# Cross-attention in a two-layer decoder: softmax row totals from interleaved ones in the weighing products

## What was changed

The tile of values is filled with ones, and the values of a head are written to every second column, so that the weighing product gives, in the 32 rows of a head, 16 rows of weighted sums and between them 16 rows that each hold the row total. Four blocks of 112 columns (one for each quad) replace two. ScalarE copies the four blocks to SBUF; four transfers per batch, strided by two over the partitions, sort them into a tile of sums and a tile of totals, both in the order of channels. VectorE inverts the totals (128 x 224 elements, where it was 112 x 16), and GpSimd multiplies. The accumulator of the exponential, the transpose of the totals, the products that spread them, and their copies go. The value bias is no longer added to the sums: it is multiplied by the output weights once, ahead of the batches, and joins the output bias. ScalarE now copies the transposed probabilities of every second head, VectorE those of the others. The heads are taken in order.

```diff
-            total = k.sb(c2, "xattn_total", [L, 2, NHEAD])
             pt = k.sb(c2, "xattn_pt", [KC, PT_RING, CK, L])
-            recip = k.sb(c2, "xattn_recip", [NHEAD, L])
-            spread = k.sb(c2, "xattn_spread", [P, DH * L])
-            o_sb = k.sb(c2, "xattn_o_sb", [P, 2, DH * L])
+            o_sb = view(g.region_small, 0, [P, 2, QUADS, L])
+            value_sum, power_sum = view(g.region_small, 2 * QUADS * L, [P, 2, DH, L]), view(g.region_small, 2 * (QUADS + DH) * L, [P, 2, DH, L])
...
-            bo_ps = o_ps[:, 0, 2 * DH * L:2 * DH * L + 1]
+            bias_ps = o_ps[:, 0, QUADS * L:QUADS * L + 2 + DH]
...
-            def head(n):
-
-                return n // (2 * QUAD) * 2 * QUAD + n % QUAD * 2 + n // QUAD % 2
-
             def copies(b, n):
 
 
-                if n % QUAD == QUAD - 1:
-                    return pt_ready[1], QUADS * b + n // QUAD + 1
-                return pt_ready[0], (NHEAD - QUADS) * b + n // QUAD * (QUAD - 1) + n % QUAD + 1
-
-            def sums(s, m):
-                return o_ps[:, s, m * L:(m + 1) * L]
-
-            def recip_by_head(s):
-                return o_ps[0:NHEAD, s, DH * L:(DH + 1) * L]
-
-            def recip_by_channel(s):
-                return o_ps[:, s, DH * L:2 * DH * L]
+                return pt_ready[n % 2], NHEAD // 2 * b + n // 2 + 1
+
+            def sums(s, r):
+                return o_ps[:, s, r * L:(r + 1) * L]
...
+                def move_sums(b, s):
+
+                    sp.wait_ge(o_copied, b + 1)
+                    wait(sp, o_scaled, b - 1)
+                    after_wait(sp, g)
+                    for e, to in enumerate((value_sum, power_sum)):
+                        for n in range(2):
+                            sp.dma_start(to[n * HALF:(n + 1) * HALF, s], o_sb[e::2, s, n::2]).then_inc(o_moved[s], 16)
...
+                    if b > 0:
+                        move_sums(b - 1, (b - 1) % 2)
...
+                for b in range(B - 3, B):
+                    move_sums(b, b % 2)
...
+                def scale_sums(b, s):
+
+                    pool.wait_ge(inverted, b + 1)
+                    pool.tensor_tensor(merged[:, :, chunk(b, L)], value_sum[:, s], power_sum[:, s], ALU.mult).then_inc(o_scaled, 1)
+
+                pool.memset(v[:], 1.0).then_inc(v_filled, 1)
...
+                    if b > 0:
+                        scale_sums(b - 1, (b - 1) % 2)
+                for b in range(B - 3, B):
+                    scale_sums(b, b % 2)
...
+                        wait(pe, o_copied, b - 1)
...
-                            mm = pe.matmul(sums(s, r // 2)[rows], v[:, s, c, head(n)], pt[:, n % PT_RING, c], start=(r % 2 == 0 and c == 0), stop=(r % 2 == 1 and c == CK - 1),
+                            mm = pe.matmul(sums(s, r)[rows], v[:, s, c, n], pt[:, n % PT_RING, c], start=(c == 0), stop=(c == CK - 1),
                                            tile_position=(0, i * 2 * HD), skip_group_check=True)
                     mm.then_inc(pv_done, 1)
-
-                def turn_recip(b, s):
-                    pe.wait_ge(inverted, b + 1)
-                    pe.transpose(recip_by_head(s), total[:, s], g.ident[0:L, 0:L]).then_inc(r_turned, 1)
-
-                def spread_recip(b, s):
-                    pe.wait_ge(r_copied, b + 1)
-                    for m in range(DH):
-                        mm = pe.matmul(recip_by_channel(s)[:, m * L:(m + 1) * L], own_rows[:, m * P:(m + 1) * P], recip[:], start=True, stop=True)
-                    mm.then_inc(r_ready, 1)
...
-                        if h == 3 and precedes(b):
-                            turn_recip(b - 1, 1 - s)
-                        if h == 5 and precedes(b):
-                            spread_recip(b - 1, 1 - s)
...
-                    mm = pe.matmul(bo_ps, g.mean_w[:], bo[:, m:m + 1], start=(m == 0), stop=(m == DH - 1))
+                    pe.matmul(bias_ps[:, 0:1], g.mean_w[:], bo[:, m:m + 1], start=(m == 0), stop=(m == DH - 1))
+                for m in range(DH):
+                    for c in range(DH):
+                        pe.matmul(bias_ps[:, 2 + m:3 + m], w_o[:, c, m * P:(m + 1) * P], bv[:, c:c + 1], start=(c == 0), stop=(c == DH - 1))
+                pe.wait_ge(bv_weighed, 1)
+                for m in range(DH):
+                    pe.matmul(bias_ps[:, 1:2], g.mean_w[:], bo[:, m:m + 1], start=(m == 0), stop=False)
+                for c in range(DH):
+                    mm = pe.matmul(bias_ps[:, 1:2], g.ones[:], bv_mean[:, c:c + 1], start=False, stop=(c == DH - 1))
                 mm.then_inc(bo_summed, 1)
...
                 def invert(b, s):
-                    dve.wait_ge(p_ready, NHEAD * (b + 1))
-                    dve.reciprocal(total[:, s], total[:, s]).then_inc(inverted, 1)
-
-                def scale_sums(b, s):
-
-                    dve.wait_ge(pv_done, QUADS * (b + 1))
-                    dve.wait_ge(r_spread, b + 1)
-
-
-                    dve.tensor_tensor(o_sb[:, s], o_ps[:, s, 0:DH * L], spread[:], ALU.mult).then_inc(o_scaled, 1)
+
+                    dve.wait_ge(o_moved[s], 16 * 4 * (b // 2 + 1))
+                    dve.reciprocal(power_sum[:, s], power_sum[:, s]).then_inc(inverted, 1)
 
                 def batch(b, s):
                     for h in range(NHEAD):
                         ahead(b, s, h + 3, bias_scores)
-                        if (h + 1) % QUAD != QUAD - 1:
+                        if (h + 1) % 2 == 0:
                             ahead(b, s, h + 1, copy_probs)
-                        if h == 2 and precedes(b):
+                        if h == 12 and precedes(b):
                             invert(b - 1, 1 - s)
-                        if h == 7 and precedes(b):
-                            scale_sums(b - 1, 1 - s)
...
-                dve.tensor_scalar(bo_centred[:], bo, bo_mean[:, 0:1], None, ALU.subtract)
+                for m in range(DH):
+                    dve.scalar_tensor_tensor(bo_centred[:, m:m + 1], bo[:, m:m + 1], bo_mean[:, 0:1], bias_ps[:, 2 + m:3 + m], ALU.subtract, ALU.add)
...
-                    to = v[:, s, c].rearrange("p (n e) d -> p n e d", e=2)
-                    src = value_ps(c).rearrange("p (n e d) -> p n e d", e=2, d=HD)
-                    for e in range(2):
-                        last = act.activation(to[:, :, e, e * HD:(e + 1) * HD], src[:, :, e], ACT.Copy)
-                    last.then_inc(v_read, 1)
+                    act.activation(v[:, s, c, :, 0::2], value_ps(c).rearrange("p (h d) -> p h d", d=HD), ACT.Copy).then_inc(v_read, 1)
...
                 def exponentiate(b, s, h):
-                    if h == 0:
-
-                        wait(act, r_turned, b - 1)
-
                     wait(act, t_ready, NHEAD * b + h + 1 - RING)
                     act.wait_ge(biased, NHEAD * b + h + 1)
-                    act.activation(prob[:, h % RING], sm[:, h % RING], ACT.Exp, bias=least[:, s, head(h):head(h) + 1], scale=-1.0, accum_out=total[:, s, head(h):head(h) + 1]).then_inc(p_ready, 1)
+                    act.activation(prob[:, h % RING], sm[:, h % RING], ACT.Exp, bias=least[:, s, h:h + 1], scale=-1.0).then_inc(p_ready, 1)
...
-                def copy_recip(b, s):
-                    act.wait_ge(r_turned, b + 1)
-                    act.activation(recip[:], recip_by_head(s), ACT.Copy).then_inc(r_copied, 1)
-
-                def copy_spread(b, s):
-                    act.wait_ge(r_ready, b + 1)
-                    act.activation(spread[:], recip_by_channel(s), ACT.Copy).then_inc(r_spread, 1)
-
-                def store_sums(b, s):
-                    act.wait_ge(o_scaled, b + 1)
-                    for m in range(DH):
-                        last = act.activation(merged[:, m, chunk(b, L)], o_sb[:, s, m * L:(m + 1) * L], ACT.Identity, bias=bv[:, m:m + 1])
-                    last.then_inc(o_stored, 1)
+                def copy_sums(b, s):
+                    act.wait_ge(pv_done, QUADS * (b + 1))
+                    wait(act, o_moved[s], 16 * 4 * (b // 2))
+                    act.activation(o_sb[:, s], o_ps[:, s, 0:QUADS * L].rearrange("p (r l) -> p r l", l=L), ACT.Copy).then_inc(o_copied, 1)
 
                 def cast_first(n):
                     if n == 0:
@@ -1842,14 +1818,10 @@
                         ahead(b, s, h + 3, exponentiate)
                         if b < NCH - 1 and h in CAST_QUERIES_AT:
                             cast_queries(OTHERS + 1 + b, CAST_QUERIES_AT.index(h))
-                        if (h + 1) % QUAD == QUAD - 1:
+                        if (h + 1) % 2 == 1:
                             ahead(b, s, h + 1, copy_probs)
-                        if h == 3 and precedes(b):
-                            copy_recip(b - 1, 1 - s)
-                        if h == 6 and precedes(b):
-                            copy_spread(b - 1, 1 - s)
-                        if h == 10 and precedes(b):
-                            store_sums(b - 1, 1 - s)
+                        if h == 1 and precedes(b):
```

(39 more changed lines are left out.)

## The program it belongs to

```python
q = x @ Wq + bq
kv = context @ Wkv + bkv
k, v = jnp.split(kv, 2, axis=-1)
q = q.reshape(B, Lq, H, hd).transpose(0, 2, 1, 3)
k = k.reshape(B, Lk, H, hd).transpose(0, 2, 1, 3)
v = v.reshape(B, Lk, H, hd).transpose(0, 2, 1, 3)
q = _larope(q, Lq)
k = _larope(k, Lk)
scores = jnp.einsum('bhqd,bhkd->bhqk', q, k) * SCALE
scores = jnp.where(context_mask[:, None, None, :], scores, -jnp.inf)
attn = jax.nn.softmax(scores, axis=-1)
out = jnp.einsum('bhqk,bhkd->bhqd', attn, v)
out = out.transpose(0, 2, 1, 3).reshape(B, Lq, H * hd)
return out @ Wo + bo
```

## Baseline

| | us |
|---|---|
| time, median of 3 runs | 2005.91 (2004.71 to 2008.57) |
| the profiled execution: its time | 2002.13 |
| the profiled execution: its span | 2000.3 |
| PE busy | 1761.7 (88%) |
| DVE busy | 1446.0 (72%) |
| ACT busy | 1055.5 (53%) |
| POOL busy | 993.8 (50%) |

### One profiled run, no edit

One profiled execution on the slowest core, in us unless ns is written; L12 is line 12 of the kernel. 1 busy time (PEld: TensorE's weight loads), 2 busy tenths in 40 slices (PEclk: granted clock), 3 DMA queues, 4 the chain that ended last, 5 costly groups with the idle time before them and its releaser, 6 DMA issues. The chain is left out here.

```text
span 2000.3 us, 33819 instructions
## 1 busy us (share of the span) xinstructions
PE 1761.7 (88%) x11070; PEld 1103.8 (55%) x11070; DVE 1446.0 (72%) x2729; ACT 1055.5 (53%) x2220; POOL 993.8 (50%) x740
## 2 busy tenths in 40 slices
PE   7957887889889999898799999997889989998799
PEld 4433444444567676654444444444744746665699
DVE  6768999995578888748677666664764368886893
ACT  4776667672588787734666566564322231114342
POOL 1269889892462222004577777775000028664342
PEclk9979999999899999999899999998999989999899
DMA  2043444342587656231166565734830053435540
GB/s 72 0 124 111 138 139 128 121 129 78 121 172 163 160 143 161 62 131 34 45 214 213 187 210 171 234 101 122 277 99 1 17 162 123 136 117 179 196 142 17
DMA packets 138165, 257.47 MB, mean 129 GB/s; under 512 B 30662, under 2 KB 94823, under 8 KB 135319
## 3 DMA queue, kind: packets, MB, share of 16 engines
q1 hardware_dynamic: 120358, 212.16, 35.7%
q0 software_dynamic: 13824, 37.77, 6.1%
q10 hardware_dynamic: 3808, 5.38, 1.1%
HBM read 205.82 MB, written 49.44 MB: 128 GB/s over the span
## 5 line engine op out<-in xcount | busy, mean ns | idle before, releaser
L2355 POOL TENSOR_TENSOR soft_power<-soft_logit,soft_high 128x1024 f32<-128x1024 f32 x28 | 66.2, 2365 | 290.1 <-DVE soft_high L2429 289.8
L3211 PE MATMUL moe_up_ps<-moe_w_tile,ahead 128*64 128x352 f32 x1152 | 190.9, 475 | 1.3 <-issue 0.9
L3355 ACT ACTIVATE moe_w_tile<-moe_w 128x1216 f32 x144 | 175.2, 1218 | 24.4 <-issue 20.7
L3148 POOL DMA_INDIRECT moe_y<-ahead,moe_where x144 | 155.8, 1082 | 63.5 <-issue 39.6
L1791 ACT ACTIVATE xattn_prob<-xattn_sm,xattn_least 112x375 f32<-112x375 f32 x256 | 154.9, 606 | 51.8 <-DVE xattn_least L1692 47.0
L3142 POOL DMA_INDIRECT ahead<-moe_tok,moe_where x144 | 149.6, 1039 | 56.9 <-issue 43.0
L1692 DVE CUSTOM_DVE_ANT_0 xattn_sm<-xattn_s_ps,wide 112x375 f32<-112x375 f32 x256 | 138.1, 544 | 51.9 <-PE xattn_s_ps L1574 30.5
L1584 PE MATMUL xattn_pt_ps<-ident,xattn_prob 112*125 112x112 f32 x768 | 130.7, 279 | 24.0 <-ACT xattn_pt L1797 13.5
L1584 PEld LDWEIGHTS xattn_pt_ps<-ident,xattn_prob 112*125 112x125 f32 x768 | 112.1, 189 | 63.7 <-ACT xattn_prob L1791 42.6
L1023 POOL TENSOR_TENSOR mamba_x_state<-mamba_x_state,mamba_cx_all 128x896 f32<-128x896 f32 x64 | 133.6, 2088 | 27.0 <-DVE mamba_x_state L1081 26.8
L1017 POOL TENSOR_TENSOR xn<-mamba_u,mamba_b_all 128x896 f32<-128x896 f32 x64 | 133.5, 2088 | 13.8 <-DMA mamba_b_all<-mamba_b 13.8
(11 more groups left out here) (454 smaller groups left out, 4282.5 us busy)
## 6 DMA issues: line engine op xcount, KB each, us to landing
moe_w<-moe_w SPq DMA_DIRECT2D x64, 480.0 KB
soft_w<-soft_w SPq DMA_DIRECT2D x16, 1024.0 KB, 6.9
mamba_b_all<-mamba_b SPq DMA_DIRECT2D x32, 448.0 KB
mamba_cx_all<-mamba_c SPq DMA_DIRECT2D x32, 448.0 KB, 4.0
mamba_cy_all<-mamba_c SPq DMA_DIRECT2D x32, 448.0 KB, 4.9
moe_w_tile<-moe_y SPq DMA_DIRECT2D x14, 1024.0 KB, 7.9
soft_logits<-soft_logit SPq DMA_DIRECT2D x28, 512.0 KB, 2.8
soft_logit<-soft_logits SPq DMA_DIRECT2D x14, 1024.0 KB, 5.1
```

The lines of the kernel that those rows point to most:

```text
L3148: pool.indirect_dma_start(y_dram, bass.IndirectOffsetOnAxis(ap=where[:, 1, t:t + 1], axis=0), y_sb[:, 2 * s + i], None).then_inc(y_stored[ ...
L3211: mm = pe.matmul(up_ps[n * HALF:(n + 1) * HALF, i, 0:2 * I], xT[:, s % 2, at:at + HALF], w_tile[:, s, i, n, h * 2 * I:(h + 1) * 2 * I], st ...
L3355: place_weights = weight_placer(act, 0, lambda to, src: act.activation(to, src, ACT.Copy))
```

## On the chip

Run time went up by 0.67%.

The changed kernel took 2016.86 us (median of 10 runs, 2013.27 to 2021.08) against 2004.34 us for the one before in runs beside it: 0.67% slower, ratio 1.0067 with a 95% interval from 1.0052 to 1.0082. The profiled execution took 2017.0 us, its span 2015.2 us against 2000.3.

What follows compares the result with a forecast made beforehand. The prediction took TensorE, busy 281.35 of 310 us, to be the bound in the sixteen batches. Its terms, -15.3 + 3 - 2 + 4 + 2 = -8 us, gave 1998 us, range 1985 to 2014.

Steps and rivals of the forecast that it cites:

- -15.3 us for TensorE's products: Over the stage, TensorE loses the totals' transpose (4.2 us) and spreading products (11.1 us), counted nearly in full: 15.3 us saved.
- +3 for the reciprocal: In VectorE's queue, the reciprocal grown to 1546 ns adds 0.2 us of waiting per batch, 3 us.
- -2 for a lighter ScalarE: In the batches, ScalarE loses more work than it gains, which gives back about 2 us of waits.
- +4 at the stage's end: Behind the last weighing, a copy, four transfers, the 1.5 us reciprocal and a GpSimd product add 4 us.
- +2 at its start: At the stage's start, bias products add ten small instructions or more to TensorE, 2 us.
- The rival that had the right time: Late transfers hold up VectorE's reciprocal at head 12, 1 to 2 us each batch: 2016 us, chance one in five.

## Looking back

### Why the prediction was wrong

The prediction said 1998 us, 0.3% faster, as -15.3 us for TensorE's products, +3 for the reciprocal, -2 for a lighter ScalarE, +4 at the stage's end and +2 at its start. The kernel became 0.67% slower (2016.86 against 2004.34 us). **Main cause: the work taken from TensorE was worth next to nothing in the changed kernel, while what was added stands on paths that set the time: a 1.55 us reciprocal in VectorE's queue costs 8.2 us over the sixteen batches by the profile with it cut (6 us of them in places that repeat from profile to profile), the longer division behind the last batch 4.2 us, and the bias products ahead of the first 3.4 us.**

- **The step that failed: TensorE's 15.3 us counted nearly in full.** It was read from a busy time of 281 of 310 us. With products of the same shapes put back into the changed kernel, the batches took 315.5 us against 316.2 without them, and the quarter of a batch that holds them grew by 0.06 us for 0.95 us of work. Without them TensorE waits, eleven times and 6.0 us in all in the later batches, for VectorE's key rotation ahead of the first value product; with them that wait is gone. From before to after this quarter of a batch shortened by 0.19 us (5.09 to 4.90). A share of 91% said that TensorE was busiest, not that the next engine in line was far behind: ScalarE and VectorE at 80% each were a few tenths of a microsecond behind it at this point. Nor was the block on VectorE what hid the gain: with the reciprocal cut as well as the products gone, the batches took 308.0 us against 309.2 before, 1.2 us less (4.2 less in the twelve later batches, 3.1 more in batches 1 to 3) where the removed products and the lighter ScalarE had been put at 17.3; and the products put back beside the cut reciprocal lengthened their quarter by 0.05 us. The term was also too large as a sum: the busy times of groups of matrix products overlap, and putting back products whose groups count 11.5 us in the twelve later batches raised TensorE's busy time there by 6.8 us.

- **The reciprocal was costed right and its effect too low.** Its length was forecast as 1546 ns and measured as 1548. Its effect was put at 3 us; cutting it to one query column took 8.2 us from the batches in the profile. In batches 4 to 15 it costs about a third of a microsecond in its own quarter (5.32 against 4.98 us) where 0.2 had been estimated, 4.1 us of the 8.2 and the part that every profile repeats. Batches 1 to 3 gave 2.8 us (1.5 in another pair of kernels with and without the cut), and 1.3 us lie in the later batches where the context load's waits vary by as much. The early batches had not been looked at apart. The total times show the same sign: with the reciprocal cut the kernel was 0.48% slower than the one before in place of 0.67%, which is 4 us, and the two intervals overlap.

- **A term that the sum lacked: TensorE's clock.** Before, the granted clock was full from the first weighing to the last; after, it was at 1.2 GHz in place of 2.4 for 13.6 us, nearly all of it in batches 1 to 3, and three transposes took 0.81 us where they take 0.48. These three batches account for 5.9 of the 7.0 us that the sixteen lost. With the reciprocal cut the lower-clock time was still 10.2 us and the three batches still 3.1 us longer than before; with the products put back on TensorE it was 13.6 us as without them. Ahead of the three falls TensorE had stood once for 1.30 us, once for 1.19 and 1.41 us, and once for 1.18 us. A single wait doesn't settle it: the kernel before had three of 1.44 to 1.45 us at like points, with its clock full behind them. What makes the difference stays open. The Trainium skill, "TensorE: Matmul & The Clock Gate", Part 1 ("The HAM clock gate"), says that the clock follows recent activity and that the point of a change moves from run to run for the same work. That the falls stand behind waits of 1.2 to 1.4 us agrees with the first; no run here tests the second.

- **A part of it in the early batches: VectorE and GpSimd get in each other's way.** In two of the three early batches the mask operation behind the reciprocal lasted 1.04 and 1.26 us in place of 0.29, and ended 0.2 us after the GpSimd operation that was running when it began; in the kernel before it never took over 0.35 us. The Trainium skill, "SBUF — State Buffer", section "Who interferes with whom", says that a scalar operation of VectorE in its two-port mode and a GpSimd operation hold a shared pair of ports exclusively, the second one blocking till the first is done. The trace agrees in what it shows: the mask waits out the rest of the GpSimd operation, here and in 21 more masks of the changed kernel's variants, while one that began 0.10 us after its GpSimd operation did not. Before, no mask began beside a GpSimd operation. The reciprocal stands right ahead of the mask, but it is not alone in moving it there: with it cut, one mask in the early batches still took 1.40 us. And the first fall of the clock came in a batch without such a mask, so this is not the whole of what the early batches lost.

- **The 2 us for a lighter ScalarE were not measured by themselves.** TensorE's waits for ScalarE between 612 and 850 us, which is nearly all of the twelve later batches, went from 15.5 to 13.5 us; that is of this size, and what it gave the total is not shown. What was measured is the relief of VectorE that came with the new split of the copies: with the old 12 to 4 split the changed kernel took 2061.55 us, 3.0% more than the kernel before. VectorE then had 2.0 us more per batch beside the reciprocal, and TensorE ran at its lower clock for 92 us in place of 13.6.

- **The ends were right in kind.** The stage's end was forecast as +4 and measured as +4.2 us, the start as +2 and measured as +3.4, the length of the sixteen bias instructions in TensorE's queue; without them the first weighing came 3.9 us earlier, some of it by a clock that was full for longer there.

- **The rival that had the right time had the wrong mechanism.** The prediction named 2016 us for the case in which VectorE waits for the four transfers in each batch. VectorE waited for them 0.2 us in all before the last batch's division, so that the number came close by luck. With transfers thinned to one partition the batches were 3.0 us shorter, all of it in a quarter that varied by 0.4 us per batch between kernels with full transfers. A late transfer did hold VectorE for 2.37 us once, in one batch of one experiment, so the margin is thin; but it isn't what made this kernel slower.

The account is not closed to the last microsecond. The total of the run in which both the reciprocal was cut and the products put back (319.5 us for the batches, against 308.0 with the cut alone) would also fit a TensorE that becomes the bound once the block is gone; its extra time lies in batches with late loads, and not where the products are. The forecast's terms as measured, 0 for the products, 8.2, 4.2 and 3.4, add up to 15.8 us against 14.9 us between the two profiles and 12.5 us between the medians of ten runs.

### What to carry to other kernels

Where one engine is busy for 91% and two others for 80% in a pipeline of short steps, work taken from the first is worth only what lies between it and the next wait at that very point: look at what the step behind the removed one waits for, on the other engine's timeline, before the removed time enters a sum, and take it from the engine's busy time over a stretch, not from groups whose rows overlap. Moving small steps into one long instruction on an engine that feeds the busiest one costs more than its length says where it meets other work; cost it in the busiest batches, not in the mean. A prologue and a tail are paid in full, so count them in instructions and in transfer latencies, not as remainders.

### What the runs showed of the hardware

- A VectorE operation of 0.29 to 0.35 us (a scalar operation on 112 x 375 one-byte values) took 1.04 to 1.40 us when it began 0.4 us or more into a GpSimd elementwise operation of 1.5 to 1.9 us, and ended 0.21 us after that operation in all 23 such cases of the eight profiles; begun 0.10 us into one, it took 0.29. With the old split of the copies in the changed kernel, where this came about in most batches, its median was 1.21 us, and batches 4 to 13 took 3.5 us longer each than in the changed kernel.
- Waits of TensorE of 1.2 to 1.9 us were followed by 3.4 or 6.8 us at half the clock in the changed kernel and its variants, once a wait of 0.8 us was, and once a wait of 1.30 us was not; nor were the three of 1.44 to 1.45 us in the kernel before.
- The rows of matrix products that follow each other overlap: in the twelve later batches of the kernel before, the busy times of TensorE's groups add up to 283 us, and TensorE was busy for 214.0 us.
- The same context load of 375 KB took 3.3 to 4.4 us from issue to landing (medians) in the eight kernels, and TensorE's wait for it lay between nothing and 6.2 us per run. Effects of 3 us in the total can't be read without taking this wait out.
